# A state-space mixer in one kernel: both halves' intra-chunk matmuls in one run, the output weight's split spread over the pairs, C's projection moved into the last pair

## The chip, the cores and the metric

The kernel runs on one core of a Trainium2 chip. The metric is the device time of one execution in microseconds. Engines: TensorE (PE, its weight loads PEld), VectorE (DVE), ScalarE (ACT), GpSimd (POOL), and SyncE (SP), which here issues every DMA. Each engine runs its own list of instructions in order; they hand work to each other by semaphores.

## The reference

The input x has 1024 tokens of 512 features. It is layer-normalised (xn), and the output is `x + s * g`: s is a Mamba-2 style mixer of xn, g the SiLU of a small mixture-of-experts layer of xn. Nearly all of the time goes into s:

```
proj = xn @ in_proj_w.T                 # gate 8192 | x 8192 | B 1024 | C 1024 | dt 128
xBC  = silu(causal_conv(x, B, C; 4 taps) + conv_b)
dt   = softplus(dt + dt_bias);  dA = -exp(A_log) * dt
# 128 heads of 64 channels, 8 groups of 16 heads share one B and one C of 128 states
y    = scan over tokens: state = exp(dA)*state + dt * B (outer) x;  y = C . state  + D * x
g    = y * silu(gate);  g = g / rms(g over the 1024 channels of a group) * norm_w
s    = g @ out_w.T
```

The scan is done in chunks. Within a chunk, `y_intra = (C B^T * decay * dt) x` is a masked matrix product; a chunk's contribution to the state is `B^T (dt * decay * x)`; between chunks the state is carried; `y_inter = (C * exp(cum)) state`. The reference uses chunks of 32 tokens, which the kernel is free to replace by another size since the sum is the same.

## The kernel before

The kernel has a prologue (layer norm, the dt scalars, the mixture-of-experts factor) of some 76 us, and then the mixer, a loop written out over the eight groups. A chunk has 128 tokens, so there are eight chunks, and the 1024 tokens are two halves (`h`) of 512, which is a PSUM bank's width. The 1024 channels of a group are eight pairs (`p`) of two heads (`a`), 128 channels each.

All wide matrix products are done as three products of split operands (`split_terms`): an operand is written as a rounded high part and a low part, and hi·hi, hi·lo and lo·hi are added up in one PSUM bank. ScalarE makes the high part, GpSimd or VectorE subtracts it to get the low part. The scan's products are plain float32.

`project(g, n, h)` (L767 to 788) is one half of one weight tile's projection, 12 matmuls of 512 columns. The tiles of a group are numbered n = 0 (B), 1 (C), then x and gate of each pair: 2, 3, 4, 5 and so on to 17; 18, 19, 20 are tiles 0, 1, 2 of the next group. Even tiles go to banks 0 and 1, odd ones to banks 4 and 5. An x, B or C tile is then convolved: ScalarE writes the last tap and the bias (`take`), VectorE adds three taps (`convolve`), ScalarE takes a tanh, VectorE forms the SiLU (`silu`). A gate tile gets `tanh_gate` (ScalarE) and `silu_gate` (VectorE).

Once a group has B and C, `score` forms C B^T of every chunk, `take_scores` masks it into `sc`, and `turn_b` turns B. Then come the pairs. For pair p and half h:

- `turn_x` (PE, L834) turns the x tile to tokens in rows, in bank 2; `xdt_` (VectorE) multiplies it by dt into `xdt`; `xdl_` (GpSimd) multiplies by the decay to the chunk's end into `xdl`.
- `states` (PE, L844) forms the chunks' states in bank 3; `carry` (VectorE, L1155) runs the recurrence over the chunks, seven small steps of a half, into `prev`.
- `decays` (ScalarE, L961) forms, for each head a, exp of the decay differences into `lm[:, 2h + a]` (four small operations and one wide one) and exp(cum) into `e2`. `decayed_scores` multiplies `lm` by the scores: three of a pair's four products are on VectorE (L1175), the fourth on GpSimd (L686).
- `intra` (PE, L857) is 16 matmuls with 64 columns of weights each, so that each uses half of the array's columns, into bank 6; `inter` (PE, L872) is 6 or 8 matmuls of full width into bank 7.
- `combine` (VectorE, L1180) is three operations: D·x + intra (`y_sum`), inter times `e2` (`inter_scaled`), and their sum (`y_done`).
- `gate` (GpSimd, L691) multiplies by the gate into `gT`; `square` (ScalarE) and `add_sq` (GpSimd) add up g² for the norm.

On TensorE pair p runs, in this order: intra and inter of half 1 of the pair before, `turn_x` of half 0, a projection half, `turn_x` and `states` of both halves around a second projection half, `intra` of half 0, a projection half, `inter` of half 0, a projection half. The projections are those of the next pair.

Output: `g @ out_w.T` for eight token chunks m. `high_g` (ScalarE) and `low_g` (VectorE) split a chunk of `gT`; `output(g, m)` (PE, L797) is 24 matmuls of 512 columns in bank 2, 3, 6 or 7; `add_out` (VectorE) scales the result by the norm `rs` and adds it to `oacc`. The output weight `ow` of a group is loaded by DMA once the outputs of the group before are through, scaled by `norm_w` (`scale_out`, one p in each pair), and split at the group's end: eight copies on ScalarE (`high_out`, L996), two subtractions on GpSimd and six on VectorE (`low_out`). The high parts have no buffer of their own: they stand in `zb`, `xdl`, `btok` and `lm` once these are free, which sets the order `OW_ORDER`.

The output of group g is computed at the head of group g + 1. There TensorE's order is: `project(1, 0)` (C's first half), intra and inter of the last pair's half 1, `project(1, 1)`, outputs 0 and 1, the variance, outputs 2 and 3, `project(2, ·)`, outputs 4 to 7, `project(3, ·)`, `score`, `turn_b`, pairs. For output 0 the last pair's half 0 must have gone through `combine`, `gate`, `square`, `high_g(0)` and `low_g(0)`.

Every step waits by `need(engine, event, group, count)`. Nothing is planned at run time: the order on each engine is that of its `group` function.

## Time and profile before

| | before |
|---|---|
| time, median of 3 runs | 1731.27 us (1730.29 to 1733.58) |
| the profiled execution's own time | 1735.52 us |
| its span, first to last instruction | 1733.8 us |
| mean granted TensorE clock | 0.988 of full speed |
| TensorE busy | 1683.3 us (97%), 9960 matmuls |
| weight loads busy | 1387.9 us (80%) |
| VectorE busy | 1398.2 us (81%) |
| ScalarE busy | 1171.6 us (68%) |
| GpSimd busy | 873.1 us (50%) |
| DMA | 140.56 MB, mean 81 GB/s |

The time is that of an execution without the profiler; the span is from the profiled one. Busy is the time in which an engine had at least one instruction in work; matmuls overlap in the pipeline, so a busy TensorE is one that is always fed. A matmul of 512 columns is shown with 0.39 us, but the next starts 0.23 us after it. Times in rows are microseconds from the span's start; group 3's pairs run from 720 to 854, its output starts at 863.50. The larger costs by line: the projections (L785) 473.6, 450.5 and 448.1 us for their three terms, the decays (L969) 325.0 us on ScalarE, the convolution (L1111) 276.8 us on VectorE, the gate (L696) 244.0 us on GpSimd.

### The profile page before, as it was taken

To read this page: it belongs to the slowest core of one execution; us is meant where nothing else is said; L and a number is where in the kernel's file an instruction comes from. 1 tells how busy PE (TensorE), PEld (TensorE's weight loads), DVE (VectorE), ACT (ScalarE), POOL (GpSimd) and SP (SyncE) were. 2 spreads that over 40 slices of the span, in tenths; PEclk is the share of its full clock that TensorE was granted. 3 is DMA by queue.
4 is the path that set the end of the run, shared out by engine and by line. 5 is a ranking of instruction groups with operands and counts; after the bars stand their busy time and mean duration, and the time that the engine had idled before them with its cause. 6 is when DMAs were issued, how large, how long until landed. Compare 5 with 4: busy or idle time off the path is not lost.

```text
span 1733.8 us, 28797 instructions
## 1 busy us (share of the span) xinstructions
PE 1683.3 (97%) x9960; PEld 1387.9 (80%) x9960; DVE 1398.2 (81%) x2307; ACT 1171.6 (68%) x2438; POOL 873.1 (50%) x650
## 2 busy tenths in 40 slices
PE   6899999999999999999999999999999999999978
PEld 6678878888788887888788887888878888788867
DVE  7779995799849997599966998489984999759984
ACT  3268872788638884488836887378854788358870
POOL 2236661467506663166623666057641667226663
PEclk9999999999999999999999999999999999999999
DMA  3333220423112221223113232133212222123213
GB/s 110 118 131 105 80 68 13 134 92 92 44 73 92 80 80 37 98 86 92 50 37 126 82 92 62 36 100 103 80 44 91 81 87 68 37 98 104 68 50 121
DMA packets 78623, 140.56 MB, mean 81 GB/s; under 512 B 18320, under 2 KB 20368, under 8 KB 77328
## 3 DMA queue, kind: packets, MB, share of 16 engines
q1 hardware_dynamic: 78480, 138.73, 24.9%
q8 instruction: 81, 1.33, 0.3%
q14 instruction: 62, 0.51, 0.1%
HBM read 132.41 MB, written 6.30 MB: 80 GB/s over the span
## 4 chain that ended last, share of the span: by engine, by line
PE 54%; POOL 20%; issue 13%; ACT 3%; DVE 2%; DMA 0%; POOLq 0%; SPq 0%; ACTq 0%; DVEq 0%
PE ps L785 23%; PE ps L815 19%; POOL gT L696 7%; POOL wl L675 4%; PE ps L867 3%; POOL xdl L681 3%; POOL sqa L705 3%; PE ps L878 3%; PE ps L854 3%; POOL lm L689 2%; PE ps L841 2%; ACT lm L969 1%; PE ps L794 1%; DVE ow_r L1198 1%; PE ps L825 1%
## 5 line engine op out<-in xcount | busy, mean ns | idle before, releaser
L785 PE MATMUL ps<-xnT_hi,wh 128*128 128x512 f32 x1144 | 473.6, 414 | 5.6 <-PEq L46 5.2
L785 PE MATMUL ps<-xnT_hi,wl 128*128 128x512 f32 x1144 | 450.5, 394 | 0.0
L785 PE MATMUL ps<-xnT_lo,wh 128*128 128x512 f32 x1144 | 448.1, 392 | 0.0
L969 ACT ACTIVATE lm<-cb,sTg 128x128 f32<-128x128 f32 x1024 | 325.0, 389 | 115.6 <-PE ps L815 115.6
L696 POOL TENSOR_TENSOR gT<-y,zb 128x512 f32<-128x512 f32 x128 | 244.0, 1906 | 208.9 <-DVE y L1192 208.8
L1111 DVE SCALAR_TENSOR_TENSOR acc<-ps,cpar,acc 128x1023 f32<-128x1023 f32 (+2 forms) x216 | 276.8, 1281 | 50.6 <-ACT acc L949 42.0
L681 POOL TENSOR_TENSOR xdl<-xdt,sTg 128x512 f32<-128x512 f32 x128 | 136.9, 1069 | 281.6 <-issue 205.9
L675 POOL TENSOR_TENSOR wl<-wraw,wh 128x512 fp32r<-128x512 f32 x141 | 182.6, 1295 | 158.9 <-ACT wh L942 158.7
L785 PEld LDWEIGHTS ps<-xnT_hi,wh 128*128 128x128 f32 x1144 | 216.2, 189 | 53.2 <-issue 15.8
L785 PEld LDWEIGHTS ps<-xnT_hi,wl 128*128 128x128 f32 x1144 | 215.6, 188 | 49.6
L785 PEld LDWEIGHTS ps<-xnT_lo,wh 128*128 128x128 f32 x1144 | 216.8, 190 | 39.1
L954 ACT ACTIVATE th<-acc 128x1024 f32<-128x1024 f32 x80 | 85.0, 1062 | 199.7 <-DVE acc L1111 199.7
L1169 DVE SCALAR_TENSOR_TENSOR prev<-prev,cdecg,ps 128x64 f32<-128x64 f32 x768 | 181.0, 277 | 12.6 <-PE ps L854 1.3
L1178 DVE TENSOR_TENSOR lm<-lm,sc 128x512 f32<-128x512 f32 x192 | 169.8, 910 | 0.0
L977 ACT ACTIVATE lm<-lm 128x512 f32<-128x512 f32 x256 | 159.9, 625 | 3.1
L975 ACT ACTIVATE e<-cb 64x512 f32<-64x512 f32 x256 | 159.5, 623 | 3.1
L705 POOL TENSOR_TENSOR sqa<-sqa,sqb 128x512 f32<-128x512 f32 x112 | 142.3, 1292 | 28.8 <-ACT sqb L982 28.8
L867 PE MATMUL ps<-lm,xdt 128*64 128x128 f32 x2048 | 140.9, 280 | 0.0
L867 PEld LDWEIGHTS ps<-lm,xdt 128*64 128x64 f32 x2048 | 109.9, 137 | 30.1 <-issue 22.4
L854 PE MATMUL ps<-xdl,btok 128*128 128x128 f32 x896 | 126.6, 281 | 3.1 <-DVE prev L1169 2.7
L1212 DVE SCALAR_TENSOR_TENSOR oacc<-ps,rs,oacc 128x512 f32<-128x512 f32 x64 | 47.9, 748 | 100.9 <-PE ps L815 99.3
L878 PE MATMUL ps<-ct,prev 128*128 128x128 f32 x896 | 128.7, 284 | 0.3 <-DVE y L1192 0.3
(209 smaller groups left out, 3020.0 us busy)
## 6 DMA issues: line engine op xcount, KB each, us to landing
cb<-cum_rows SPq DMA_DIRECT2D x128, 512.0 KB, 3.8
wraw<-wt_in SPq DMA_DIRECT2D x144, 256.0 KB, 2.7
ow<-owt_in SPq DMA_DIRECT2D x8, 2048.0 KB, 7.8
xin<-x_in SPq DMA_DIRECT2D x8, 256.0 KB, 4.4
ffn_factor<-ff SPq DMA_DIRECT2D x8, 256.0 KB, 4.5
xc<-ffn_factor SPq DMA_DIRECT2D x8, 256.0 KB, 2.8
xc<-x_in SPq DMA_DIRECT2D x8, 256.0 KB, 3.0
out<-th SPq DMA_DIRECT2D x8, 256.0 KB, 2.0
```

The lines of the kernel that those rows point to most:

```text
L675: did(pool.tensor_tensor(wl[:, n % 3, :], wraw[:, n % 2, :], wh[:, n % 3, :], ALU.subtract), w_lo)
L681: did(pool.tensor_tensor(xdl[:, sl(h)].rearrange("p (c a q) -> p c a q", c=CH, a=2), xdt[:, sl(h)].rearrange("p (c a q) -> p c a q", c=CH, ...
L696: did(pool.tensor_tensor(gT[:, p, sl(h)], y[:, h, :], zb[:, p % 2, sl(h)], ALU.mult), gated)
L705: i = pool.tensor_tensor(sqa[:, sl(h)], sqa[:, sl(h)], sqb[:, h, :], ALU.add)
L785: mm = pe.matmul(bank(proj_bank(n, h)), wt[:, n % 3, k * P:(k + 1) * P], xt[:, k, sl(h)], start=i == 0, stop=i == 3 * KT - 1)
L815: mm = pe.matmul(bank(OUT_BANKS[m % 4]), gt, wt, start=i == 0, stop=i == 3 * NP - 1)
L854: mm = pe.matmul(bank(3)[:, chunk(c)], btok[:, cc], xdl[:, cc], start=True, stop=True)
L867: mm = pe.matmul(bank(6)[a * HP:(a + 1) * HP, chunk(c)], xdt[:, (h * CH + c) * CS + a * HP:(h * CH + c) * CS + (a + 1) * HP], lm[:, 2 * h ...
L878: mm = pe.matmul(bank(7)[:, chunk(c)], prev[:, cc - 1, :], ct[:, chunk(cc)], start=True, stop=True)
L969: i = act.activation(lm[:, 2 * h + a, chunk(c)], cb[:, a, chunk(cc)], ACT.Relu, bias=sT[:, 0, cc, 2 * p + a:2 * p + a + 1], scale=-1.0)
L1111: did(dve.scalar_tensor_tensor(acc[:, k:], proj_banks(n)[:, 0:L - k], par[:, K - 1 - k:K - k], acc[:, k:], ALU.mult, ALU.add), conv)
L1169: did(dve.scalar_tensor_tensor(prev[:, cc, w], prev[:, cc - 1, w], cdec[:, cc, 2 * p + a:2 * p + a + 1], bank(3)[:, c * CS + a * HP:c * CS ...
```

## The change

- **Joint run.** `intra` of both halves of pair p - 1 now runs at the start of pair p, half 0 then half 1 without another matmul between them; half 0 writes bank 6 and half 1 bank 2. `turn_x` moves from bank 2 to bank 3, which it shares with `states`. `inter` of half 0 follows the run, `inter` of half 1 stands behind the first projection half. For the last pair, half 0's `intra` and `inter` stand at the end of its own group and half 1's at the head of the next.
- **Score products.** Two of the four are on VectorE (half 0), two on GpSimd (half 1).
- **Orders.** VectorE combines half 0 of the pair before at the head of a pair, and `convolve` stands between the two carries; ScalarE's takes stand between the decays; GpSimd gates both halves of the pair before within a pair.
- **Output weight.** Four of the eight high parts get a buffer of their own (`owh`), and their scaling, copy and subtraction (GpSimd) are done in pairs 1 to 5. Parts 4 to 7 are scaled in pairs 5 and 6 and copied in the last pair, ahead of the squares; GpSimd subtracts part 4, VectorE parts 5 to 7.
- **C's projection.** In groups 0 to 6 the last pair also runs `project(19, ·)`, which is the next group's C; the head of the next group has none.
- **End of a group.** `high_g(0)` goes ahead of the last pair's `square`, `low_g(0)` behind the `low_out`s. Output 0 waits for the last pair's second `y_sum`, whose bank it takes.

```diff
@@ buffers
+        OW_OWN = 4
+        OW_POOL = 5
+        owh = sb("owh", [P, OW_OWN, HID], F32R)
-        OW_ORDER = (2, 3, 4, 5, 6, 7, 0, 1)
-        OW_POOL = 2
-        G_EARLY = 5
+        INTRA_BANK = (6, 2)
         def ow_high(p):
-            if p < 2:
-                return lm_r[:, p, :]
-            if p < 4:
-                return zb_r[:, 0, sl(p % 2)]
-            return (xdl_r if p < 6 else btok_r)[:, sl(p % 2)]
+            if p < OW_OWN:
+                return owh[:, p, :]
+            return zb_r[:, 0, sl(p % 2)] if p < 6 else xdl_r[:, sl(p % 2)]
@@ GpSimd
+            def decayed_scores(g, p, a):
+                need(pool, decay, g, 4 * p + 3 + a)
+                did(pool.tensor_tensor(lm[:, 2 + a, :], lm[:, 2 + a, :], sc[:, sl(1)], ALU.mult), m_done_pool)
...
                 for p in range(NP):
                     xdl_(g, p, 0)
                     if p:
-                        gate(g, p - 1, 1)
+                        gate(g, p - 1, 0)
                     if 6 + 2 * p < tiles(last):
                         low(g, 6 + 2 * p)
                     xdl_(g, p, 1)
-                    decayed_scores(g, p)
+                    if p:
+                        gate(g, p - 1, 1)
+                    decayed_scores(g, p, 0)
                     if p:
                         add_sq(g, p - 1, 0)
+                    decayed_scores(g, p, 1)
+                    if p:
                         add_sq(g, p - 1, 1)
                     if 7 + 2 * p < tiles(last):
                         low(g, 7 + 2 * p)
-                    gate(g, p, 0)
-                for i in range(OW_POOL):
-                    low_out(g, i)
+                    if 2 <= p < 2 + OW_OWN:
+                        low_out(g, p - 2)
+                low_out(g, OW_OWN)
+                gate(g, NP - 1, 0)
@@ TensorE
             def output(g, m, back):
-                    event, k = ((xdt_done, 2 * NP), (state_step, 13 * NP), (y_sum, 2 * NP), (y_done, 2 * NP))[m]
+                    event, k = ((y_sum, 2 * NP), (state_step, 13 * NP), (y_sum, 2 * NP - 1), (y_done, 2 * NP))[m]
             def turn_x(g, p, h):
-                if (p, h) == (0, 0):
-                    need(pe, s_out, g, 1)
+                if h:
+                    need(pe, xdt_done, g, 2 * p + 1)
+                elif p == 0:
+                    need(pe, s_out, g, 2)
                 else:
-                    need(pe, xdt_done, g, 2 * p + h)
+                    need(pe, state_step, g, 13 * p)
             def states(g, p, h):
+                if h:
+                    need(pe, state_step, g, 13 * p + 7)
                 else:
-                    need(pe, state_step, g, 13 * p + 7 * h)
+                    need(pe, xdt_done, g, 2 * p + 2)
             def intra(g, p, h, back=0):
-                need(pe, m_done, g, 3 * p + 2 + h, back)
-                if h:
-                    need(pe, m_done_pool, g, p + 1, back)
+                need(pe, m_done_pool if h else m_done, g, 2 * p + 2, back)
...
             def group(g, first, last=False):
-                project(g, 1, 0)
-                if not first:
+                if first:
+                    project(g, 1, 0)
+                    project(g, 1, 1)
+                else:
                     intra(g, NP - 1, 1, 1)
                     inter(g, NP - 1, 1, 1)
-                project(g, 1, 1)
-                if not first:
                     output(g, 0, 1)
...
                 for p in range(NP):
                     more = p + 1 < NP
                     if p:
+                        intra(g, p - 1, 0)
                         intra(g, p - 1, 1)
-                        inter(g, p - 1, 1)
+                        inter(g, p - 1, 0)
                     turn_x(g, p, 0)
                     if more or not last:
                         project(g, 4 + 2 * p, 0)
+                    if p:
+                        inter(g, p - 1, 1)
                     turn_x(g, p, 1)
+                    if more or not last:
+                        project(g, 4 + 2 * p, 1)
                     states(g, p, 0)
                     if more or not last:
-                        project(g, 4 + 2 * p, 1)
+                        project(g, 5 + 2 * p, 0)
                     states(g, p, 1)
-                    intra(g, p, 0)
-                    if more:
-                        project(g, 5 + 2 * p, 0)
-                    inter(g, p, 0)
-                    if more:
+                    if more or not last:
                         project(g, 5 + 2 * p, 1)
+                    if not more:
+                        intra(g, p, 0)
+                        inter(g, p, 0)
@@ ScalarE, pairs
-                    decays(g, p, 1, 0)
-                    decays(g, p, 1, 1)
                     if not more and not last:
                         halve_b(g, 2)
                     if more or not last:
                         take(g, 3 + p, 4 + 2 * p, 0)
+                    decays(g, p, 1, 0)
                     if more or not last:
                         take(g, 3 + p, 4 + 2 * p, 1)
+                    decays(g, p, 1, 1)
+                    if not more:
+                        for i in range(OW_OWN, NP):
+                            high_out(g, i)
                     if p:
                         square(g, p - 1, 0)
-                        square(g, p - 1, 1)
                     if 7 + 2 * p < tiles(last):
                         high(g, 7 + 2 * p)
-                    scale_out(g, p)
                     if more:
                         tanh(g, 3 + p)
+                    if p:
+                        square(g, p - 1, 1)
+                    if more:
                         tanh_gate(g, p + 1, 0)
+                    if 1 <= p <= OW_OWN:
+                        scale_out(g, p - 1)
+                        high_out(g, p - 1)
+                    elif OW_OWN < p < 7:
+                        for i in range(2):
+                            scale_out(g, 2 * p - 6 + i)
+                    if more:
                         tanh_gate(g, p + 1, 1)
-                for i in range(NP):
-                    if i == G_EARLY:
-                        square(g, NP - 1, 0)
-                        high_g(g, 0, 0)
-                    high_out(g, i)
+                high_g(g, 0, 0)
+                square(g, NP - 1, 0)
@@ VectorE, pairs
+                    if p:
+                        combine(g, p - 1, 0)
                     xdt_(g, p, 0)
                     if p:
+                        silu_gate(g, p, 1)
+                    decayed_scores(g, p, 0)
+                    if p:
                         combine(g, p - 1, 1)
-                    decayed_scores(g, p, 0, 0)
                     xdt_(g, p, 1)
+                    decayed_scores(g, p, 1)
                     carry(g, p, 0)
-                    decayed_scores(g, p, 0, 1)
-                    decayed_scores(g, p, 1, 0)
-                    carry(g, p, 1)
                     if more:
                         convolve(g, 3 + p)
-                    combine(g, p, 0)
+                    carry(g, p, 1)
                     if more:
                         silu(g, 3 + p)
                         silu_gate(g, p + 1, 0)
-                        silu_gate(g, p + 1, 1)
-                for i in range(OW_POOL, NP):
-                    if i == G_EARLY:
-                        low_g(g, 0, 0)
-                    low_out(g, i)
+                    else:
+                        combine(g, p, 0)
+                for p in range(OW_POOL, NP):
+                    low_out(g, p)
+                low_g(g, 0, 0)
```

## Rows read from the trace of the kernel before

**Rows 1.** Busy us by stretch: length, then each engine, granted clock, DMA share, GB/s.
```profile
824.14:841.80 17.66, 17.66 (x117) 14.58 (x116) 16.68 (x31) 15.46 (x34) 12.25 (x9) 1.00 0.31 89
863.50:925.18 61.68, 61.67 (x282) 50.92 (x283) 34.03 (x37) 19.83 (x31) 10.19 (x7) 0.97 0.22 69
```
**Rows 2.** What TensorE waits for: us in total, times, longest.
```profile
PE ps L815 <- DVE gT_r L1204: 18.1, 8, 4.9
```
**Rows 3.** Chain of waits, one pair: start, us, line, matmuls (x).
```profile
824.21 1.02 PE ps L867 x16
825.23 1.09 PE ps L878 x8
...
829.96 0.89 PE ps L854 x8
...
833.63 0.84 PE ps L854 x6
834.47 1.02 PE ps L867 x16
835.49 2.96 PE ps L785 x12
838.46 0.67 PE ps L878 x6
839.12 2.75 PE ps L785 x12
```
**Rows 4.** Order of time, weight loads of that pair's first run: start, us, idle before.
```profile
824.13 0.85 PEld L867 LDWEIGHTS ps<-lm,xdt 128*64 128x64 f32 x16 [0.35 <-issue]
```
**Rows 5.** Order of time, TensorE at the end of group 3.
```profile
852.07 1.09 PE L867 MATMUL ps<-lm,xdt 128*64 128x128 f32 x16
...
863.50 0.50 PE L815 MATMUL ps<-zb_r,gh 128*128 128x512 f32 x1 [1.86 <-DVE gT_r L1204]
```
**Rows 6.** Order of time, ScalarE from the last tanh to `high_g(0)`.
```profile
840.06 1.06 ACT L954 ACTIVATE th<-acc 128x1024 f32<-128x1024 f32 x1 [1.81 <-DVE acc L1111]
...
842.91 1.28 ACT L969 ACTIVATE lm<-cb,sTg 128x128 f32<-128x128 f32 x4
...
852.31 0.19 ACT L1020 ACTIVATE cpar_b<-cpar_b 128x5 f32<-128x5 f32 x1
...
853.88 1.15 ACT L982 ACTIVATE sqb<-gT 128x512 f32<-128x512 f32 x2
...
858.92 1.03 ACT L1015 CAST gh<-gT 128x1024 fp32r<-128x1024 f32 x1
```
**Rows 7.** Order of time, VectorE: a convolution, then the end of group 3.
```profile
836.11 3.92 DVE L1111 SCALAR_TENSOR_TENSOR acc<-ps,cpar,acc 128x1023 f32<-128x1023 f32 x3
...
853.62 0.74 DVE L1184 SCALAR_TENSOR_TENSOR y<-xc,dn,ps 128x512 f32<-128x512 f32 x1
...
854.87 0.56 DVE L1192 TENSOR_TENSOR y<-ps,y 128x384 f32<-128x384 f32 x1
...
862.24 1.21 DVE L1204 TENSOR_TENSOR gT_r<-gT,gh 128x1024 fp32r<-128x1024 f32 x1
```
**Rows 8.** Order of time, GpSimd: two gates, and the sums between them.
```profile
841.83 2.19 POOL L696 TENSOR_TENSOR gT<-y,zb 128x512 f32<-128x512 f32 x1 [1.36 <-DVE y L1192]
...
854.58 2.54 POOL L705 TENSOR_TENSOR sqa<-sqa,sqb 128x512 f32<-128x512 f32 x2 [0.82 <-ACT sqb L982]
857.07 1.28 POOL L696 TENSOR_TENSOR gT<-y,zb 128x512 f32<-128x512 f32 x1
```
**Rows 9.** Chain of waits: output matmuls 0 and 1 after groups 0 and 3.
```profile
250.86 11.39 PE ps L815 x48
...
863.50 12.93 PE ps L815 x48
```
**Rows 10.** TensorE by stretch around the first projection of the mixer, columns as in rows 1.
```profile
76.40:81.55 5.15, 0.00 (x1) 0.78 1.03 381
81.55:87.00 5.45, 5.45 (x15) 0.59 0.75 236
```

More of the change, by code:

```diff
@@ L807, in output @@
                 i = 0
-                for n, p in enumerate(OW_ORDER):
-                    if m == 0 and n < OW_POOL:
-                        need(pe, ow_lo_pool, g, n + 1, back)
+                for p in range(NP):
+                    if m == 0 and p < OW_POOL:
+                        need(pe, ow_lo_pool, g, p + 1, back)
                     elif m == 0:
-                        need(pe, ow_lo_dve, g, n - OW_POOL + 1, back)
+                        need(pe, ow_lo_dve, g, p - OW_POOL + 1, back)
                     ghi = g_high(m)[:, p * P:(p + 1) * P]
@@ L857, in intra @@
             def intra(g, p, h, back=0):
-                need(pe, m_done, g, 3 * p + 2 + h, back)
-                if h:
-                    need(pe, m_done_pool, g, p + 1, back)
-                if (p, h) == (0, 0):
+                need(pe, m_done_pool if h else m_done, g, 2 * p + 2, back)
+                if p:
+                    need(pe, y_sum, g, 2 * p + h - 1, back)
+                else:
                     need(pe, b_out, g, 2)
-                else:
-                    need(pe, y_sum, g, 2 * p + h, back)
                 for c in range(CH):
                     for a in range(2):
-                        mm = pe.matmul(bank(6)[a * HP:(a + 1) * HP, chunk(c)],
+                        mm = pe.matmul(bank(INTRA_BANK[h])[a * HP:(a + 1) * HP, chunk(c)],
                                        xdt[:, (h * CH + c) * CS + a * HP:(h * CH + c) * CS + (a + 1) * HP],
@@ L973, in decays @@
                 need(act, inter_scaled, g, 2 * p + h - 1)
+                if p == 0:
+                    need(act, out_made, g, 0)
                 rows = slice(a * HP, (a + 1) * HP)
@@ L994, in scale_out, with high_out @@
                 did(act.activation(ow[:, p, :], ow[:, p, :], ACT.Copy, scale=dn[:, 1, p:p + 1]), ow_scaled)
[L996 to L1004 removed]
+            def high_out(g, p):
+                need(act, ow_scaled, g, p + 1)
+                if p < OW_OWN:
+                    need(act, out_made, g, 0)
+                elif p < 6:
+                    need(act, gated, g, 2 * NP - 2)
+                else:
+                    need(act, chunk_states, g, 2 * NP)
                 did(act.copy(ow_high(p), ow[:, p, :]), ow_hi)
@@ L1150, in xdt_ @@
                 did(dve.tensor_tensor(xdt[:, sl(h)].rearrange("p (c a q) -> p c a q", c=CH, a=2),
-                                      bank(2).rearrange("p (c a q) -> p c a q", c=CH, a=2),
+                                      bank(3).rearrange("p (c a q) -> p c a q", c=CH, a=2),
                                       sT[:, 1, h * CH:(h + 1) * CH, 2 * p:2 * p + 2].unsqueeze(3)
@@ L1173, in carry, with decayed_scores @@
                         n += 1
-            def decayed_scores(g, p, h, a):
-                need(dve, decay, g, 4 * p + 2 * h + a + 1)
-                did(dve.tensor_tensor(lm[:, 2 * h + a, :], lm[:, 2 * h + a, :], sc[:, sl(h)], ALU.mult), m_done)
+            def decayed_scores(g, p, a):
+                need(dve, decay, g, 4 * p + a + 1)
+                did(dve.tensor_tensor(lm[:, a, :], lm[:, a, :], sc[:, sl(0)], ALU.mult), m_done)
             def combine(g, p, h, back=0):
@@ L1183, in combine @@
                 need(dve, gated, g, 2 * p + h - 1, back)
-                did(dve.scalar_tensor_tensor(y[:, h, :], xc[:, p % 2, sl(h)], dn[:, 0, p:p + 1], bank(6),
+                did(dve.scalar_tensor_tensor(y[:, h, :], xc[:, p % 2, sl(h)], dn[:, 0, p:p + 1], bank(INTRA_BANK[h]),
                                              ALU.mult, ALU.add), y_sum)
```

36 lines of the change are left out of this document (12 added, 24 removed).

## The prediction

> **What bounds the kernel now.** I read first which engine is full in the stretches of one group, then what TensorE waits for, then the chain of waits through one pair, then the end of a group engine by engine. In a pair TensorE is busy 17.66 of 17.66 us, VectorE 16.68, ScalarE 15.46, GpSimd 12.25; from the first output matmul to the next group's pairs it is busy 61.67 of 61.68 [rows 1]. What it waits for is nearly one thing: 18.1 us, eight times, output matmul 0 waits for the split of g (L1204) [rows 2], 1.86 to 1.89 us at the first seven ends of a group, 4.93 at the last; one of the seven stands in [rows 5]. So a gain has to come out of TensorE's own stream or those eight places, and a loss out of a new wait of TensorE.
>
> **The joint run.** A pair before holds two runs of `intra`, 16 matmuls each on half the array's columns [rows 3]. The 16 weight loads of one take 0.85 us and begin 0.35 us after the load before them, not ahead of it [rows 4]; the run takes 1.02 on the chain, so 0.17 is lost in leaving it. What follows is dearer too: eight `inter` matmuls take 1.09, eight `states` 0.89; a projection takes 2.96 behind `intra`, 2.75 behind `inter`. Ahead of it: six `states` take 0.84, six `inter` 0.67 [rows 3]. Two runs thus cost 2 x 1.02, and 0.17 + 0.20 + 0.21 around them; one run of 32 costs 2 x 0.85 + 0.17, and 0.20 behind it. That is 2.62 against 2.07, some 0.5 less; putting the pair together in its new order from the same pieces gives 17.14 for 17.66, and I take 0.52. Ends: 0.16 (only the run's own 0.17 goes, the rest stays where it was) and 0.60. There are seven joint runs in a group (the last pair's two halves still stand apart), so -3.6 us a group.
>
> **Whether the others keep up in a pair.** The work that moves: one score product from VectorE to GpSimd, one `ow` copy on ScalarE and one subtraction on GpSimd in four of eight pairs. VectorE falls to about 15.9, ScalarE rises to 16.0, GpSimd to 12.25 + 1.3 + 1.3 = 14.9, under 17.14. The new waits, counted from the start of a pair: `turn_x` and `states` now share a bank, so `states` of half 0 waits for both `xdt` products. VectorE has these at about 9.4, after `combine` of both halves of the pair before; TensorE comes there at 10.0. `convolve` now stands between the two carries: it starts behind the first half's carry at about 12.8 (`states` end at 10.95; the other half's carry takes 836.11 - 834.47 = 1.64 [rows 3, 7], and a copy of some 0.2), and ends 3.92 later [rows 7] at 16.7; SiLU is through at 19.4, `turn_x` needs it at 19.7. The second joint half waits for GpSimd's second product: ScalarE's square of the pair before at 15.1, then sum and product on GpSimd at 1.27 each [rows 8], 17.7, where TensorE asks at 18.0. The slack is 0.3 everywhere, so I take no stall; ends 0 and 1.2 a pair (below). Weights, row sums and their loads on SP keep their places in the order, with more than 4 us to spare. In pair 0 `turn_x` now waits for both score evictions instead of one: under 0.1 us in a full group, some 0.7 in the first, where TensorE waits for VectorE there already.
>
> **The end of a group.** This decides. Before, `intra` of the last pair's first half starts at 852.07 and output 0 at 863.50 [rows 5]: 11.43 us, of which TensorE works 9.55, with two projections of C among it, about 5.75 (2.75 to 2.96 each [rows 3]). These now stand ahead of `intra`. Left beside the same chain are 3.8 us: both `intra`, both `inter`. So if the chain keeps its length, the wait grows from 1.9 to 7.6. The chain after, from the start of the last pair: `intra` of half 0 at 17.14. ScalarE's tanh of the pair before starts at 16.75 behind `convolve` (as at 840.06 behind 836.11 [rows 6, 7]). Up to the square of pair 6, half 0, ScalarE then has 1.06 for it, ten operations of some 0.54 (gate tanh, square, scale, and the four `ow` copies that are now ahead of the square; two squares took 1.15), four decay sets 852.31 - 842.91 = 9.40, 0.2 for the halving and 1.35 for two takes up to 853.88 [rows 6]: 17.4, that is 17.0 in the last pair, and the square ends at 17.6. GpSimd has four operations queued ahead of the gate of the last pair: sum, score product, sum, 1.27 each, then an `ow` subtraction, priced between 1.28 and 2.19 by the gate alone and beside VectorE [rows 8]; 1.5 taken, as the nearer. The gate itself, with the same ends, 1.5. It could start at about 20.3, where VectorE has y (855.43 - 852.07 = 3.36 before [rows 5, 7]), but it starts at 22.9 and ends at 24.4. Then ScalarE's copy of g 1.03 and square 0.58 [rows 6], VectorE's subtraction 1.21 and, new, the first step of `combine`, 0.74 [rows 7], since half 1's `intra` now sits in output 0's bank; with 0.2 for four hand-overs, output 0 starts at 28.2. The wait is 28.2 - 17.14 - 3.8 = 7.3; ends 6.8 and 8.6 by GpSimd's ends. The spread copies do not shorten the chain: ScalarE's four copies now delay GpSimd's sums.
>
> **The clock.** After the wait of 1.86 the 48 output matmuls took 12.93 us, after the first group's 11.39 [rows 9]; 12.9 is the rule at seven of eight, so 1.54 is paid now. After 5.15 us of idleness the granted clock was 0.59 for 5.45 us [rows 10]: 4.5 us at 1.2 GHz, 2.2 lost. Afterwards I take 2.2, so +0.65 more than now; ends 0, and 1.3 with twice that extra.
>
> **Sum.** An inner end: -3.6 + (7.3 - 1.9) + 0.65 = +2.4, seven times +17. The last group has no projections in its last pair and waits 4.93 already; by the same walk +1. The first group's start +0.7. Together +18.5 on a profiled 1735.5 us (span 1733.8), which lies 0.2% above the median of 1731.3; applied to the median, 1750 us. Its own range, from a wait of 6.8 with nothing more lost to the clock (+10) to 8.6 with twice the extra (+35): 1741 to 1766.
>
> **Rivals.**
> Faster, 1725: GpSimd is not late. If the gate starts as y is there (20.3), it ends at 21.6 and output 0 starts at 25.3; the wait is 4.4, an end costs -3.6 + 2.5 + 0.3 = -0.8, eight ends -6. The point from which this decides is the gate's start: before about 20.7 the joint runs win, after it the wait does. For it: GpSimd is the least busy engine, and the sums wait for nothing but ScalarE, which has 1.2 us to spare in a pair. Against: the order in its queue is fixed, and the four copies stand ahead of the square.
>
> Far slower, 1775: the joint run waits in every pair for the product that moved to GpSimd. The gate took 2.19 beside VectorE and 1.28 alone [rows 8]; if sum and product both lose 0.9 so, the slack of 0.3 becomes a wait of 1.5, half of which is given back because a late pair also starts the next one's ScalarE later: 0.5 to 0.7 in 48 pairs, 24 to 34 on top. Against: beside `convolve` the sums took 2.54 for two [rows 8], and in the new order sum and product fall beside `convolve` and carry again.
> The Trainium skill, SBUF — State Buffer, section "Who interferes with whom", has a port pair shared by VectorE and GpSimd that one of them holds for a whole instruction; by it the move to GpSimd would cost as in this rival wherever VectorE's operation has two operands in SBUF. The gate's 2.19 agrees, the 2.54 beside `convolve`, which reads PSUM, as well.
>
> The joint run buys nothing, 1772: if the loss sits in the matmuls themselves, 32 cost twice 16, and 22 to 29 us come back. Against: the idle of the weight loads stands only at the run's edges.
>
> **How the numbers follow.** Forecast 0.57; faster by the gate 0.20; far slower by GpSimd 0.12; no gain of the run 0.05; the rest, 0.06, near zero. Within 0.2%, 3.5 us, is about what a measurement of this kernel can tell from no change. The forecast's low edge and the remainder give 0.11 to "same"; slower is 0.69, faster 0.20. Both signs are in play, so the range runs from 1723 (the faster case) to 1772.
>
> **What would show it.** Right: pairs of about 17.1 with one run of 32 at 1.9; a wait of 6 to 8 us ahead of output 0 at seven ends, the released output 0 waiting for VectorE's first `combine` step, GpSimd's gate starting over 2 us after y; output matmuls at half clock behind it. Wrong: a gate that starts within 0.4 us of y, a wait under 5 us, pairs at 17.6, or pairs in which `intra` waits for GpSimd.

## The result

| | before | after |
|---|---|---|
| time, median | 1732.42 us (1730.29 to 1736.82) | 1766.99 us (1763.66 to 1769.70) |
| profiled span | 1733.8 us | 1765.6 us |
| mean granted TensorE clock | 0.988 | 0.978 |

The changed kernel is slower: 1.0195 times the time before, 95% interval 1.0168 to 1.0223. The two medians lie 34.6 us apart, the two profiled spans 31.8. The forecast was 1750, its own range 1741 to 1766, the whole range 1723 to 1772: the direction is right, and the loss is nearly twice what was forecast (1.85 times).

Busy time of each engine, from the first part of the page of after:

```profile
PE 1671.3 (95%) x9960; PEld 1395.6 (79%) x9960; DVE 1324.9 (75%) x2219; ACT 1168.7 (66%) x2438; POOL 990.3 (56%) x738
```

TensorE is busy 12 us less than before and VectorE 73 less, GpSimd 117 more. The time went into waits. What TensorE waits for in after (us in total, times, longest), beside [rows 2]:

```profile
PE ps L819 <- DVE gT_r L1220: 46.3, 8, 6.0
...
PE ps L861 <- DVE xdt L1167: 11.8, 16, 3.3
...
PE ps L872 <- POOL lm L689: 2.4, 8, 0.9
PE ps L861 <- DVE prev L1186: 2.0, 1, 2.0
PE ps L883 <- DVE y L1209: 1.3, 1, 1.3
```

Output 0 (L819) now waits 46.3 us instead of 18.1, and `states` (L861) waits for VectorE's `xdt`, which no row of before showed. Stretches of after (length, then each engine, granted clock, DMA share, GB/s), beside [rows 1]: a pair, the last pair of group 3 up to its `intra`, the first output to the next pairs, and the start of that output:

```profile
816.32:833.61 17.29, 17.29 (x117) 14.58 (x116) 15.69 (x30) 15.94 (x36) 14.93 (x12) 1.00 0.29 94
850.90:868.84 17.94, 17.36 (x118) 14.59 (x117) 13.65 (x30) 17.81 (x40) 12.04 (x10) 1.00 0.12 36
879.23:941.39 62.16, 62.16 (x280) 51.07 (x281) 31.52 (x33) 19.83 (x31) 10.18 (x7) 0.96 0.21 69
879.23:884.00 4.77, 4.77 (x12) 3.76 (x13) 4.70 (x5) 1.23 (x2) 3.46 (x3) 0.52 0.47 73
```

**The pairs.** The busy times of a pair are those forecast (VectorE 15.9, ScalarE 16.0, GpSimd 14.9). Its length is not. TensorE in group 4, the joint runs and the `states` that waited (order of time; the bracket is the idle time before, and what ended it):

```profile
954.99 1.97 PE L872 MATMUL ps<-lm,xdt 128*64 128x128 f32 x32
972.11 1.97 PE L872 MATMUL ps<-lm,xdt 128*64 128x128 f32 x32
982.76 1.13 PE L861 MATMUL ps<-xdl,btok 128*128 128x128 f32 x8 [0.56 <-DVE xdt L1167]
990.00 1.97 PE L872 MATMUL ps<-lm,xdt 128*64 128x128 f32 x32
1007.28 1.97 PE L872 MATMUL ps<-lm,xdt 128*64 128x128 f32 x32
```

From one joint run to the next: 17.12, 17.89, 17.28, and then 17.3 to the group's end. The first is the 17.14 of the forecast. The second has a wait of 0.56, as the last pair has behind the last joint run (0.57, 17.91 long up to its `intra`); the others have none that is written as one, there the loss is in the weight loads. In group 3, weight loads (first row), then VectorE, then GpSimd of one pair:

```profile
826.35 0.97 PEld L861 LDWEIGHTS ps<-xdl,btok 128*128 128x128 f32 x8 [0.35 <-issue]
```
```profile
822.51 1.13 DVE L1195 TENSOR_TENSOR lm<-lm,sc 128x512 f32<-128x512 f32 x1 [0.56 <-ACT lm L986]
...
825.55 0.68 DVE L1167 TENSOR_TENSOR xdt<-ps,sTg 128x512 f32<-128x512 f32 x1
826.15 0.68 DVE L1195 TENSOR_TENSOR lm<-lm,sc 128x512 f32<-128x512 f32 x1
```
```profile
822.05 1.04 POOL L681 TENSOR_TENSOR xdl<-xdt,sTg 128x512 f32<-128x512 f32 x1
823.06 1.74 POOL L696 TENSOR_TENSOR gT<-y,zb 128x512 f32<-128x512 f32 x1
...
826.31 1.43 POOL L681 TENSOR_TENSOR xdl<-xdt,sTg 128x512 f32<-128x512 f32 x1 [0.26 <-DVE xdt L1167]
```

VectorE's first score product (L1195) stands in its queue ahead of the second `xdt`. It waits 0.56 for ScalarE's `lm`, then takes 1.13 beside GpSimd's `xdl`, which started first; the second product, of the same shape, starts first itself and takes 0.68, and then GpSimd's next `xdl` takes 1.43 instead of 1.04. So `xdt` ends at 826.2, 9.9 after the pair's start instead of the 9.4 forecast, and `states` at 10.0 can't have its weights loaded ahead. The first pair of group 4 shows which part of this counts:

```profile
960.51 1.17 DVE L1195 TENSOR_TENSOR lm<-lm,sc 128x512 f32<-128x512 f32 x1
```

There `lm` is ready before VectorE asks for it. The product takes 1.17 beside GpSimd all the same, and still `xdt` ends 9.3 after the pair's start and the pair takes 17.12. So the stretch alone costs nothing; with the wait for `lm` ahead of it a pair loses some 0.17, and 0.77 in the second pair of a group, where the product also takes 1.75.

The Trainium skill, SBUF — State Buffer, section "Who interferes with whom", says that a VectorE instruction with two operands in SBUF contends with a GpSimd instruction that reads SBUF, and that the order of issue decides who is blocked. These rows agree, in both directions.

**The end of group 3.** The last pair starts at 850.90. GpSimd, then ScalarE, VectorE and TensorE, beside [rows 5 to 8]:

```profile
868.44 1.28 POOL L705 TENSOR_TENSOR sqa<-sqa,sqb 128x512 f32<-128x512 f32 x1 [2.99 <-ACT sqb L991]
...
872.14 1.72 POOL L711 TENSOR_TENSOR ow_r<-ow,zb_r 128x512 fp32r<-128x512 f32 x1
873.82 1.71 POOL L696 TENSOR_TENSOR gT<-y,zb 128x512 f32<-128x512 f32 x1
```
```profile
866.70 1.14 ACT L1014 CAST xdl_r<-ow 128x512 fp32r<-128x512 f32 x2
867.74 1.15 ACT L991 ACTIVATE sqb<-gT 128x512 f32<-128x512 f32 x2
875.56 1.04 ACT L1024 CAST gh<-gT 128x1024 fp32r<-128x1024 f32 x1 [6.67 <-POOL gT L696]
```
```profile
871.44 0.56 DVE L1209 TENSOR_TENSOR y<-ps,y 128x384 f32<-128x384 f32 x1
...
877.24 1.23 DVE L1220 TENSOR_TENSOR gT_r<-gT,gh 128x1024 fp32r<-128x1024 f32 x1 [1.16 <-ACT sqb L991]
878.38 0.74 DVE L1201 SCALAR_TENSOR_TENSOR y<-xc,dn,ps 128x512 f32<-128x512 f32 x1
```
```profile
868.84 1.09 PE L872 MATMUL ps<-lm,xdt 128*64 128x128 f32 x16
...
879.23 0.77 PE L819 MATMUL ps<-owh,gh 128*128 128x512 f32 x1 [5.96 <-DVE gT_r L1220]
```

GpSimd idles 2.99 us for ScalarE's square, which stands behind the copies of `ow`; then it works off its queue, and the gate starts at 873.82, 22.92 after the pair's start (forecast 22.9) and 1.8 after y was there (872.0). Output 0 starts 28.33 after it (forecast 28.2), with `y_sum` (L1201, 878.38 + 0.74 = 879.12) as the last step; the row of output 0 names L1220, which had ended 0.65 before. Its first stretch runs at a granted clock of 0.52, nearly all of it at 1.2 GHz, and 48 matmuls take 13.40 instead of the 12.93 of [rows 9].

### The profile page after: what moved, and what is told of

Read it like the earlier page. It is cut to its first block, busy times and chain, and to the rows that moved or that the text cites. A ratio compares the mean times of both kernels' runs of the same rounds, so it can differ in the third digit from the quotient of the medians.

```text
span 1765.6 us, 28870 instructions
## 1 busy us (share of the span) xinstructions
PE 1671.3 (95%) x9960; PEld 1395.6 (79%) x9960; DVE 1324.9 (75%) x2219; ACT 1168.7 (66%) x2438; POOL 990.3 (56%) x738
## 4 chain that ended last, share of the span: by engine, by line
POOL 38%; PE 33%; issue 19%; DVE 2%; ACT 2%; POOLq 0%; DMA 0%; SPq 0%; ACTq 0%; DVEq 0%
PE ps L819 19%; PE ps L789 9%; POOL lm L689 7%; POOL sqa L705 7%; POOL wl L675 7%; POOL gT L696 7%; POOL xdl L681 6%; POOL ow_r L711 2%; POOL sqa L702 1%; PE ps L798 1%; PE ps L829 1%; ACT lm L976 1%; PE ps L847 1%; DVE gT_r L1220 1%; PE ps L861 1%
## 5 line engine op out<-in xcount | busy, mean ns | idle before, releaser
L681 POOL TENSOR_TENSOR xdl<-xdt,sTg 128x512 f32<-128x512 f32 x128 | 161.2, 1260 | 311.9 <-issue 206.1
L675 POOL TENSOR_TENSOR wl<-wraw,wh 128x512 fp32r<-128x512 f32 x141 | 189.7, 1346 | 151.1 <-ACT wh L951 151.1
L705 POOL TENSOR_TENSOR sqa<-sqa,sqb 128x512 f32<-128x512 f32 x112 | 171.8, 1537 | 108.9 <-ACT sqb L991 108.9
L696 POOL TENSOR_TENSOR gT<-y,zb 128x512 f32<-128x512 f32 x128 | 193.7, 1514 | 40.1 <-DVE y L1209 40.1
L689 POOL TENSOR_TENSOR lm<-lm,sc 128x512 f32<-128x512 f32 x128 | 165.3, 1291 | 20.3 <-ACT lm L986 20.3
L861 PEld LDWEIGHTS ps<-xdl,btok 128*128 128x128 f32 x896 | 117.2, 193 | 37.3 <-issue 30.9
L958 ACT ACTIVATE acc<-ps,cpar 128x512 f32<-128x512 f32 x144 | 109.7, 768 | 47.5 <-PE ps L789 41.5
L1195 DVE TENSOR_TENSOR lm<-lm,sc 128x512 f32<-128x512 f32 x128 | 122.0, 953 | 25.4 <-ACT lm L986 25.4
L861 PE MATMUL ps<-xdl,btok 128*128 128x128 f32 x896 | 125.7, 281 | 13.8 <-DVE xdt L1167 11.8
```

The source lines that it names most:

```text
L675: did(pool.tensor_tensor(wl[:, n % 3, :], wraw[:, n % 2, :], wh[:, n % 3, :], ALU.subtract), w_lo)
L681: did(pool.tensor_tensor(xdl[:, sl(h)].rearrange("p (c a q) -> p c a q", c=CH, a=2), xdt[:, sl(h)].rearrange("p (c a q) -> p c a q", c=CH, ...
L689: did(pool.tensor_tensor(lm[:, 2 + a, :], lm[:, 2 + a, :], sc[:, sl(1)], ALU.mult), m_done_pool)
L696: did(pool.tensor_tensor(gT[:, p, sl(h)], y[:, h, :], zb[:, p % 2, sl(h)], ALU.mult), gated)
L705: i = pool.tensor_tensor(sqa[:, sl(h)], sqa[:, sl(h)], sqb[:, h, :], ALU.add)
L861: mm = pe.matmul(bank(3)[:, chunk(c)], btok[:, cc], xdl[:, cc], start=True, stop=True)
```

## The experiments

All are edits of the changed kernel unless it is said otherwise.

**Output 0's chain, or C's projection?** In e1 C's projection goes back to the head of the next group; in e2 ScalarE's squares go ahead of the copies and GpSimd's gate ahead of `low_out(4)`; e6 has both.

```diff
 e1, TensorE, head of a group, then the last pair
+                project(g, 1, 0)
                 intra(g, NP - 1, 1, 1)
                 inter(g, NP - 1, 1, 1)
+                project(g, 1, 1)
                 output(g, 0, 1)
...
-                    if more or not last:
+                    if more:
                         project(g, 5 + 2 * p, 0)
                     states(g, p, 1)
-                    if more or not last:
+                    if more:
                         project(g, 5 + 2 * p, 1)
 e2, ScalarE, last pair; GpSimd, end of a group
-                    for i in range(OW_OWN, NP):
-                        high_out(g, i)
                     square(g, p - 1, 0)
...
                     square(g, p - 1, 1)
+                    for i in range(OW_OWN, NP):
+                        high_out(g, i)
...
-                low_out(g, OW_OWN)
                 gate(g, NP - 1, 0)
+                low_out(g, OW_OWN)
```

> The changed kernel with one part undone: C's projection stands at the head of the next group again, one half ahead of the last pair's second intra and one behind it, as before. Theory Q (the wait ahead of output 0 is set by ScalarE's and GpSimd's queues in the last pair, where the four copies of the output weight stand ahead of the square, and four operations ahead of the gate): output 0 starts at the same distance from the last pair's start, 28 us, whatever TensorE does meanwhile, so TensorE waits as long in total and the time stays at 1767, within 8 us. Theory C (the wait is the cover that C's projection gave): the projection's 5.75 us stand beside the chain again, the wait of 6.0 falls under 1 us and the clock stays up, some 7 us an end: 1710 to 1720.

> The changed kernel with the last pair's two squares ahead of the four copies on ScalarE, and the last gate ahead of the output weight's subtraction on GpSimd; nothing else. Theory Q: the square of pair 6 ends 2.1 us earlier, GpSimd's sums with it, and the gate starts within 0.2 us of y; VectorE's three subtractions then become the last thing ahead of the split of g, so that 1.1 to 2.5 us come off each wait: 1747 to 1758. Theory C: the queues are not what is late, TensorE lacks its cover all the same, 1767 within 4 us.

> The parts of the first two experiments together: C's projection at the head, and the squares ahead of the copies with the gate ahead of the subtraction. Theory Q (while the queues are late C's place cannot matter, and with the queues mended it does, since y of the last pair is then there 3 us earlier): output 0 starts some 24 us after the last pair instead of 28, 4 us an end with what is left of the wait near 1 us and the clock partly up: 1728 to 1738. Theory S (two separate losses that add up): 2 and 12 us, 1753.

Measured: e1 1764.75 (ratio 1.0173, 1.0140 to 1.0206), e2 1755.31 (1.0117, 1.0084 to 1.0150), e6 1729.09 (0.9972, 0.9948 to 0.9996). Waits of TensorE in e1, then e6:

```profile
PE ps L819 <- DVE gT_r L1220: 27.0, 8, 6.0
PE ps L861 <- DVE prev L1186: 16.0, 8, 2.0
```
```profile
PE ps L861 <- DVE prev L1186: 16.0, 8, 2.0
...
PE ps L819 <- DVE gT_r L1220: 4.6, 1, 4.6
```

With C back alone, output 0 of group 3's end starts at 879.12, where it was, 28.8 after the last pair's start: TensorE waits 3.0 there, and 2.0 for the carry in the last pair, which a half of C's projection had covered. Nothing is won while the queues of ScalarE and GpSimd hold the gate. With the gate early alone, 12 us are won; with both, 38. So C's move and the late gate cost together what neither costs alone. The output matmuls of group 3 in e2, then e6:

```profile
875.29 12.63 PE ps L819 x48
```
```profile
862.78 11.12 PE ps L819 x48
```

In both kernels output 0 starts 26.9 after the last pair's start. What C's projection buys in e6 is that TensorE works through the time in which e2 waits 4.6, and that the clock is back at 1.00 for the output: the 48 matmuls take 13.4 on the mean of six inner periods in e2, from 12.6 to 14.2, and 11.3 in e6. That is 2.2 of the 2.3 by which such a period, from output 0 to output 0, is shorter.

e2 also answers the faster rival. GpSimd's gate, then VectorE:

```profile
869.52 1.64 POOL L696 TENSOR_TENSOR gT<-y,zb 128x512 f32<-128x512 f32 x1 [1.92 <-DVE y L1209]
```
```profile
869.36 0.68 DVE L1214 TENSOR_TENSOR ow_r<-ow,zb_r 128x512 fp32r<-128x512 f32 x1
869.96 3.43 DVE L1214 TENSOR_TENSOR ow_r<-ow,xdl_r 128x512 fp32r<-128x512 f32 x2
873.32 1.21 DVE L1220 TENSOR_TENSOR gT_r<-gT,gh 128x1024 fp32r<-128x1024 f32 x1
```

The gate starts with y, as that rival asked, and the wait of 4.6 is near its 4.4. But output 0 starts 26.9 after the last pair's start and not 25.3. Half of these 1.6 is y itself, there 21.1 after that start instead of 20.3, as `intra` comes at 17.91; the other half lies between the gate's start and output 0, 5.8 for 5.0. There the gate takes 1.64, and VectorE's `low_out`s, two of them in 3.43 beside GpSimd, are the last ahead of `low_g`. That rival had left VectorE out.

**The pairs.** In e3 VectorE's first product goes behind the second `xdt`; e7 is e3 with GpSimd's two products ahead of both row sums.

```diff
 e3, VectorE
-                    decayed_scores(g, p, 0)
                     combine(g, p - 1, 1)
                     xdt_(g, p, 1)
+                    decayed_scores(g, p, 0)
                     decayed_scores(g, p, 1)
 e7 besides, GpSimd
                     decayed_scores(g, p, 0)
-                    add_sq(g, p - 1, 0)
                     decayed_scores(g, p, 1)
+                    add_sq(g, p - 1, 0)
                     add_sq(g, p - 1, 1)
```

> The changed kernel with VectorE's first score product moved behind the second xdt product of the pair. Theory X (in the pairs the states wait for xdt, which is late because the score product ahead of it waits for ScalarE and then takes 1.2 to 1.8 us beside GpSimd instead of 0.68): all pairs come to 17.12 from 17.12 to 17.89, with the last pair's wait of 0.57 some 2 us a group, 1751. Theory J (a pair of the joint run is simply 17.3 long, because the states' weight loads no longer stand behind turn_x): 1767 within 4 us.

> The third experiment's kernel (VectorE's first score product behind the second xdt product) with GpSimd's two score products ahead of both row sums instead of between them. Theory X, completed by a loop (the third experiment gained 4 us only, because its later convolution made ScalarE's square late, and GpSimd's second product stands behind the sum of that square): all pairs at 17.12 and no wait of intra for GpSimd, 2 us a group, 1748 to 1753. If the pairs stay at 17.26, the loop is another: 1760 to 1763.

Measured: e3 1762.46 (1.0159, 1.0125 to 1.0193), e7 1748.17 (1.0070, 1.0046 to 1.0095). Waits of e3:

```profile
PE ps L819 <- DVE gT_r L1220: 51.4, 8, 6.5
...
PE ps L872 <- POOL lm L689: 10.2, 8, 1.3
```

In e3 the first pairs of group 4 take 17.12 without a wait for `xdt`, the sixth 17.26; of the 16 us that theory X gave, 4.5 came. The 10.2 us in the list are not joint runs but the last pair's half 1 at the eight ends, 1.3 at the inner ones, and output 0 waits 0.5 longer, as it starts 29.1 after the last pair's start instead of 28.3. In the joint runs GpSimd's second product is late by some 0.1 (the last two of group 4 take 2.09 and 2.03 for 1.97), which is where the far slower rival put its wait. The way is this: with both products together (2.14 to 2.66 beside GpSimd) VectorE reaches `convolve` later, and through tanh, square and row sum GpSimd's second product is late. In e7 that way is cut: of the waits for `xdt` and for GpSimd's product only one of 2.2 for `xdt` is left, and e7 is 18.8 us under the changed kernel. An inner period is 2.1 shorter, 1.4 of it in the pairs and 0.7 behind the last pair's start. So VectorE's product moved back only moved the loss into GpSimd's queue, until that was reordered too.

**The clock.** In e4 TensorE runs 20 matmuls into a free bank ahead of output 0, which nobody reads.

```diff
                     inter(g, NP - 1, 1, 1)
+                    warm(g)        # 20 matmuls 128x512 into bank 3
                     output(g, 0, 1)
```

> The changed kernel with 20 additional matmuls of 512 columns ahead of output 0, behind the last pair's second inter, into a free bank; their result is not used. They fill 4.6 of the 6 us that TensorE waits. If the clock that falls in the wait costs what the half-rate matmuls behind it show (13.40 us for the 48 output matmuls where 11.39 is the full-rate time), 2.0 us come back at each of eight ends: 1751. If the clock were the larger part of the loss, more than 30 us would come back, 1735. If it plays no part, 1767 within 4 us.

Measured 1751.30 (1.0092, 1.0058 to 1.0126), 15.7 us less than the changed kernel, 2.0 an end. The chain of waits in e4:

```profile
874.18 11.36 PE ps L819 x48
```

The same 48 matmuls took 13.40 after the wait of 5.96; after 1.46 of idleness they take 11.36, at a clock of 1.00. So about 2 us an end are the clock's, as the forecast's 2.2 had it.

**The joint run.** In e5 `inter` of half 0 stands between the two halves, so there are two runs of half-width matmuls again. e8 changes all of these places: C back as in e1, the squares first as in e2, `xdt` first and the products ahead of the sums as in e3 and e7, the last gate ahead of the last row sum, and output 0 and 1 with their banks exchanged so that output 0 no longer needs `y_sum`. e9 is e8 with e5's edit.

```diff
                         intra(g, p - 1, 0)
-                        intra(g, p - 1, 1)
                         inter(g, p - 1, 0)
+                        intra(g, p - 1, 1)
```

> The changed kernel with inter of half 0 put between the two halves of intra, so that each of seven pairs has two runs of 16 again; all other parts of the change stay. Theory R (a run costs 0.17 to 0.2 us at each edge, whatever stands beside it): 0.4 to 0.55 us a pair come back, 56 times: 1789 to 1798. Theory N (the run's edges are hidden or moved elsewhere): 1767 within 4 us.

> All of it: C's projection at the head, squares ahead of copies, score products ahead of row sums, the last gate ahead of the second row sum, VectorE's product behind the second xdt product, and outputs 0 and 1 with their banks exchanged, so that output 0 does not wait for combine. Theory Q and X together: pairs of 17.12, under 1 us of wait ahead of output 0, so the joint run's 3.6 us a group stay and the 1.9 of wait and 1.5 of clock of the kernel before go as well: 1680 to 1705, faster than both kernels. If a further limit takes the place of the queues, 1715 to 1735.

> Edit on the kernel with all mended (1713.8): the last pair's inter of half 0 goes back between the two halves of intra, so that each pair holds two runs of 16 half-width matmuls again; nothing else moves. In that kernel every pair takes 17.12 with no wait, so the difference is TensorE's own. Theory F (forecast's pieces: a pair gets 0.5 longer by the two runs): 56 pairs, +25 to +29, 1739 to 1743. Theory E (one more edge of a run costs what the lone edge in the trace costs, 0.29 a pair, as one pair of the split kernel read 17.41 for 17.12): +16, 1728 to 1732. Theory Z (the split costs nothing where nothing waits, as the first split run's total of +1 would have it): 1712 to 1716.

Measured: e5 1768.26 (1.0185, 1.0150 to 1.0221), e8 1713.81 (0.9873, 0.9839 to 0.9908), e9 1723.73 (0.9934, 0.9909 to 0.9960). e5 is the same as the changed kernel within the measurement, which by itself would say that the joint run is worth nothing. Its pairs show why that is wrong: all but one of group 4's take 17.39 to 17.42, where the changed kernel, with its stalls, already has 17.28 to 17.31 in most. What the run wins, the late `xdt` had taken back. In e8, whose 1713.81 lies above the 1680 to 1705 expected of it, the pairs take 17.11 to 17.17, nearly all 17.12, so e9 shows the run alone. Chain of waits in e8, then e9:

```profile
943.60 1.90 PE ps L873 x32
945.50 0.86 PE ps L884 x6
946.36 0.44 PE ps L848 x4
```
```profile
950.21 1.02 PE ps L873 x16
951.23 0.86 PE ps L884 x6
952.10 1.02 PE ps L873 x16
953.12 0.59 PE ps L848 x4
```

3.20 against 3.49, and 17.41 in every pair: one more entry into half-width matmuls costs 0.29. Theory E of e9 holds for the pair. Of its 16 us in total only 9.9 show: in three of e8's seven inner ends output 0 waits 0.72 anyway, and in the other four the clock falls (0.85 to 0.86 granted in the 11 to 12 us ahead of output 0, for 1.00 in the others) behind the wait for the carry, in e9 in three. That wait is 2.0 at all of them; why the clock falls behind some and not behind others is not shown. Two such slowed periods from output 0 to output 0, 201.38 in e8 and 203.39 in e9, differ by 2.01, which is seven times 0.29.

The Trainium skill, TensorEngine Tiling (Array Packing), section "Key Properties", says that a change of the tiling mode, though not of the tile, drains TensorE. The joined and the split pair agree, with 0.29 us for one run more.

**What is left in e8.** Its waits of TensorE are 16.7 for the carry and 7.1 for output 0. e10 puts half of C's projection back into the last pair, between the two `states`.

```diff
-                    if more:
+                    if more or not last:
                         project(g, 5 + 2 * p, 0)
                     states(g, p, 1)
 head of a group: without project(g, 1, 0)
```

> Edit on the kernel with all mended: the first half of C's projection goes into the last pair again, between the states of half 0 and those of half 1; the second half stays at the head. Theory K (the states' wait for the carry, 2.0 in each last pair, is covered by the half projection of 2.75; but output 0 then has 2.75 less ahead of it, while intra of the last pair starts 0.75 later): the carry wait goes, output 0's wait, 0 to 2 now, becomes about 1.5 to 3.5, and cold matmuls cost up to 0.9 more: 0 to +2 an end, 1712 to 1730. Theory C (the carry wait was real time lost and output 0's chain has room): 1699 to 1706.

Measured 1714.34 (0.9887, 0.9859 to 0.9915), the same as e8. Waits of e10:

```profile
PE ps L820 <- DVE gT_r L1222: 21.7, 8, 4.9
...
PE ps L862 <- DVE prev L1188: 2.6, 1, 2.6
```

Theory K: the carry's wait is covered, and output 0 waits 2.4 at each inner end instead. The 2.75 us of matmul are a cover for either wait, not for both.

**C's projection alone on the kernel before.**

```diff
                     intra(g, p, 0)
-                    if more:
+                    if more or not last:
                         project(g, 5 + 2 * p, 0)
                     inter(g, p, 0)
-                    if more:
+                    if more or not last:
                         project(g, 5 + 2 * p, 1)
 head of a group: without project(g, 1, .)
```

> The kernel before with one part of the change alone: C's projection of the next group moved into the last pair, behind the first half's intra. The intra runs, products, copies and gates stay as before. Theory W (the move takes 5.75 us of cover from output 0's wait whatever the rest does, but its intra also starts no later here, since the projections go behind it, not ahead): output 0's chain starts from the same intra as before and TensorE keeps the same work between them, so nothing changes: wait 1.9, 1730 to 1738. Theory L (the projections behind intra delay TensorE's half 1, whose results nobody waits for before output 3, while takes and weight splits that belong to them delay ScalarE's copies and squares): output 0 waits 1 to 4 more, 1740 to 1760.

Measured 1744.63 against 1737.14 for before in the same runs (1.0043, 1.0027 to 1.0059). Output 0 waits 2.58 at the inner ends, 0.70 more than before. Theory L's range has the total, but neither theory named the reason. VectorE in e11, at the end of a group:

```profile
1063.96 0.74 DVE L1184 SCALAR_TENSOR_TENSOR y<-xc,dn,ps 128x512 f32<-128x512 f32 x1
1067.16 0.57 DVE L1189 TENSOR_TENSOR ps<-ps,e 128x384 f32<-128x384 f32 x1 [2.46 <-PE ps L878]
1067.76 0.56 DVE L1192 TENSOR_TENSOR y<-ps,y 128x384 f32<-128x384 f32 x1
```

The first half of C stands between `intra`, which starts at 1062.42, and `inter`, and VectorE waits 2.46 for the latter: the last step of y starts 5.3 after `intra`, for 2.8 in [rows 5, 7]. Of these 2.5 only 0.7 reach output 0: in before the gate stood behind two row sums and started 5.0 after `intra` [rows 5, 8], in e11 it waits for y and starts at 6.0. ScalarE, which theory L accused, keeps its times up to the second square. This edit places C otherwise than the change does, so it doesn't price the change's own move; no run moves C's projection behind `intra` in the changed kernel.

## Why the prediction was right or wrong

**The end of a group, right in its place and its queue.** `intra` came at 17.94 for 17.14, GpSimd's first row sum started on the square at 17.54 for 17.6, the gate started at 22.92 for 22.9, output 0 at 28.33 for 28.2. That the gate fits to 0.02 is luck in part: the square and the three operations behind it were 0.2 quicker than forecast, the `ow` subtraction 0.2 slower. The wait is 5.96 and not 7.3, since TensorE came 0.8 later and had 4.43 of work there, not 3.8; as the chain runs without TensorE, that changes nothing in when output 0 starts. Two of the signs, a wait of 6 to 8 and a gate over 2 us after y, were missed narrowly (5.96 and 1.8) for the same 0.8. The 20.3 given for y is a slip: 17.14 + 3.36 is 20.5.

**"The slack is 0.3 everywhere, so I take no stall": this step failed.** It put `xdt` at 9.4 for `states` at 10.0, without the terms of that sum, and named neither VectorE's wait for `lm` nor a stretch of the product ahead of `xdt`. Where that product has no wait, in a group's first pair, `xdt` does end at 9.3; in all the others it waits 0.5 to 0.6, takes 1.1 to 1.8, and `xdt` ends at 9.9 to 10.5. Six pairs take 104.18 (954.99 to the last pair's start at 1059.17) instead of 102.84, and 1.34 of the gain of 3.6 are gone. e3 shows that the product's place is the cause, since the loss in the pairs goes with it; it takes away the wait and the stretch together, and only the first pairs tell the two apart. The port contention was named, but only as a danger to GpSimd; it struck VectorE, whose order of issue made it second. GpSimd's queue was next in line, as e3 showed, at the group's end above all. An inner period from output 0 to output 0 has grown by 3.94 on the mean, for a forecast of 2.4; the pairs are 1.34 of these 1.54, the end of the chain 0.13, the clock 0.22, which is 0.15 too much; that rest is not assigned. For the clock, the 48 output matmuls take 0.87 more on the mean of the six, for a forecast of 0.65. Half of it is behind the first group, where they take 13.92 and took 11.39 at full clock before [rows 9].

**The joint run.** 17.12 in a pair without a stall is what the sum gave (17.14), and the run took 1.90 for 1.87. But what e9 shows to be the run's own is 0.29, less than 0.52. The other 0.25 or so came with the new order around it (17.66 before, 17.41 with two runs in the new order); which neighbour it came from was not tried. The rival that the run buys nothing is out, though e5's total had looked like it.

**The last group: +1 was mis-sized.** Its period went from 202.97 to 207.43, +4.46. It has no projections in its last pair; its waits there are now 1.29, 3.30, 2.00 and 0.90, and 4.52 ahead of output 0, 12.0 together, where before had 0.87, 0.40, 2.72, 0.28 and 4.93, 9.2. "By the same walk" was no walk: nothing was counted for `states`, which now need both `xdt`.

**The sum.** Of the spans' difference of 31.8, 18.5 were forecast. The other 13.3 are 9.2 in six inner periods, 3.5 in the last, 1.1 in the tail behind it, and 0.5 less at the first output. The time lies 1 us above the forecast's own range. It lies within the whole range only by the edge that the case without a gain of the joint run had set, and e9 rules that case out: that it lies within is luck.

**The rivals.** GpSimd in time (e2) wins 12 us and not the 25 that lie between its price and the forecast's: y is later than it took, and VectorE is next. The far slower case did not come about: the pairs lost 1.34 a group, some 11 us and not 24 to 34, by a wait of `states` and not of the joint run. The row of 2.54 that it was argued from stands at a group's end, where VectorE runs no convolution; beside one, at 836.67, the two sums took 2.54 as well.

## What to carry to other kernels

Two causes of one wait hide each other: with C's projection back the kernel gained 2 us where the gate was late, and 26 (e2 to e6) where it was early. So work that covers a wait can look worthless while the wait's own chain is late, and cost most once that chain has been shortened. A slack of 0.3 us in a four-engine loop is no slack, unless the producers' own waits are counted, their durations are taken beside the neighbours that they will have, and the order of issue on both sides is looked at. And an edit that shows no difference may be hidden behind a stall; undo it again in a version that has none, as e9 did, before calling it worthless.

With its side effects mended the change does pay: e8, at 1713.81 us, is 1.3% faster than the kernel before. It is no longer the whole change, as C's projection is back at the head in it.

## What the runs showed of the hardware that was not expected

- A VectorE product of 0.68 us took 1.12 to 1.80 in the changed kernel where GpSimd had started first, and two products in a row took 2.14 to 2.66 in e3. Two `low_out`s took 3.43 beside GpSimd's gate and subtraction in e2, 1.72 each.
- The clock's answer to a wait is not a function of its length alone: in e10 output 0 waits 2.4 at every inner end, and two of the six periods behind them are 202.28 and 202.29 where the others are 200.63 to 200.76. Around the start of one of these two (849.71) the granted clock was 0.88, from 840 to 853; around that of a short one (1051.99) it was 1.00, from 1040 to 1053.
